# Attention and mixture of experts: the rows of negated maxima are sent by ScalarE instead of SyncE

### What is the reference?

```python
def _L0_attn_ref(x, w_attn, w_proj):
    qkv = x @ w_attn
    q, k, v = jnp.split(qkv, 3, axis=-1)          # 16 heads of 16
    ...
    att = jnp.einsum('bhqd,bhkd->bhqk', q, k) * scale
    att = jnp.where(causal[None, None, :, :], att, jnp.float32(-jnp.inf))
    att = jax.nn.softmax(att, axis=-1)
    y = jnp.einsum('bhqk,bhkd->bhqd', att, v)
    return y.transpose(0, 2, 1, 3).reshape(B, T, C) @ w_proj
...
x = x + _L0_attn_ref(_layernorm(x, axis=-1), L0_attn_w_attn, L0_attn_w_proj)
x = x + _L0_ffn_ref(_layernorm(x, axis=-1), ...)   # router, top 8 of 64 experts, gate/up/down
```

### Which lines change?

The DMAs that put a group's three kinds of rows into the Q stack are issued by ScalarE, right behind its copy into `npT` and a wait for that copy, instead of by SyncE at four places of its order. Bytes, buffers and semaphores of the rows are the same.

```diff
@@ block.sync, body
-                def negmax_rows(b, par, g):
-
-                    due(sp, s_npT, NG, b, g + 1)
-                    for n in range(3):
-                        sp.dma_start(Qs[par][KROWS + n:KROWS + n + 1, GH * g:GH * g + GH, :],
-                                     npT[GH * n:GH * n + GH, :]).then_inc(s_nrow[g], 16)
-
...
-                if on(-1):
-                    negmax_rows(i - 1, (rep - 1) % 2, 3)
...
-                if on(0):
-                    negmax_rows(i, rep % 2, 0)
...
-                if on(0):
-                    negmax_rows(i, rep % 2, 1)
...
-                if on(0):
-                    negmax_rows(i, rep % 2, 2)
-
@@ block.scalar, take, name == "npT"
                     due(act, s_np_mm, NG, b, k + 1)
                     act.activation(npT[:, :], job_b[0:3 * GH, 0:T], ACT.Copy).then_inc(s_npT, 1)
+                    due(act, s_npT, NG, b, k + 1)
+                    for n in range(3):
+                        act.dma_start(Qs[par][KROWS + n:KROWS + n + 1, GH * k:GH * k + GH, :],
+                                      npT[GH * n:GH * n + GH, :]).then_inc(s_nrow[k], 16)
```

### What does the profiler show before the change?

One profiled execution on the slowest core, in us unless ns is written; L12 is line 12 of the kernel. 1 busy time (PEld: TensorE's weight loads), 2 busy tenths in 40 slices (PEclk: granted clock), 3 DMA queues, 4 the chain that ended last, 5 costly groups with the idle time before them and its releaser, 6 DMA issues. The chain is left out here.

```text
span 854.9 us, 15073 instructions
## 1 busy us (share of the span) xinstructions
PE 604.1 (71%) x3810; PEld 361.6 (42%) x3810; DVE 502.9 (59%) x2127; ACT 363.6 (43%) x753; POOL 350.8 (41%) x537
## 2 busy tenths in 40 slices
PE   3388697897996996997996998515586566665400
PEld 1133244444544543544554454315475454454300
DVE  1486476676886885887896995762343333342322
ACT  2235474684684683684674776202121111111100
POOL 2523242252341341341341433005777676676700
PEclk9877799899998998998998999757777879878855
DMA  2657519329239149149167112125878777767489
GB/s 101 123 109 155 121 59 162 104 79 198 80 98 198 61 114 189 59 111 187 58 137 138 58 51 81 56 76 136 199 155 183 166 156 164 163 142 187 67 285 310
DMA packets 110493, 112.77 MB, mean 132 GB/s; under 512 B 6864, under 2 KB 108112, under 8 KB 110416
## 3 DMA queue, kind: packets, MB, share of 16 engines
q1 hardware_dynamic: 93088, 87.70, 43.1%
q0 software_dynamic: 12288, 18.88, 11.9%
q10 hardware_dynamic: 5040, 5.31, 1.8%
HBM read 72.42 MB, written 39.06 MB: 130 GB/s over the span
## 5 line engine op out<-in xcount | busy, mean ns | idle before, releaser
L845 DVE CUSTOM_DVE_ANT_0 junk<-ps_max,causal 128x512 bf16<-128x512 f32 (+3 forms) x512 | 226.5, 484 | 87.5 <-PE ps_max L670 83.7
L557 ACT ACTIVATE pT<-ps_exp 128x512 f32<-128x512 f32 x320 | 179.9, 593 | 110.7 <-PE ps_exp L686 109.3
L439 POOL TENSOR_SCALAR_AFFINE_SELECT pT<-pT 128x256 f32<-128x256 f32 (+1 forms) x320 | 117.4, 374 | 263.6 <-ACT pT L557 261.3
L686 PE MATMUL ps_exp<-Qs,Ks 99*128 99x512 bf16 (+3 forms) x512 | 127.4, 312 | 41.8 <-DMA Qs<-npT 40.6
L670 PE MATMUL ps_max<-Ks,Qs 96*128 96x512 bf16 (+3 forms) x512 | 129.9, 319 | 22.9 <-DMA Qs<-parts_d 11.5
L990 POOL DMA_INDIRECT acc_d<-ys,sidx x64 | 101.5, 1586 | 51.2 <-DVE gidx L1024 20.5
L701 PE MATMUL ps_pv<-pT,Va 128*32 128x512 f32 (+3 forms) x1024 | 100.7, 466 | 2.2 <-ACT oT L491 2.2
L670 PEld LDWEIGHTS ps_max<-Ks,Qs 96*128 96x128 bf16 x512 | 44.6, 101 | 125.7 <-DVE rowmax L845 47.1
L1117 PE MATMUL ps_x<-ident,xe 128*128 128x128 f32 x128 | 33.5, 351 | 76.7 <-DMA xe<-table_d,gidx 76.7
L1079 ACT ACTIVATE xeT<-ps_x 128x256 f32<-128x256 f32 x64 | 24.6, 384 | 144.1 <-PE ps_x L1117 144.1
L686 PEld LDWEIGHTS ps_exp<-Qs,Ks 99*128 99x128 bf16 x512 | 45.0, 100 | 73.1 <-issue 24.6
(11 more groups left out here) (103 smaller groups left out, 879.9 us busy)
## 6 DMA issues: line engine op xcount, KB each, us to landing
parts_d<-part SPq DMA_DIRECT2D x96, 128.0 KB
Ks<-parts_d SPq DMA_DIRECT2D x16, 384.0 KB, 5.5
Qs<-parts_d SPq DMA_DIRECT2D x16, 384.0 KB, 7.3
wg<-in_L_ffn_gate_proj_dram SPq DMA_DIRECT2D x16, 384.0 KB, 4.1
wu<-in_L_ffn_up_proj_dram SPq DMA_DIRECT2D x16, 384.0 KB, 5.6
wd<-in_L_ffn_down_proj_dram SPq DMA_DIRECT2D x16, 384.0 KB, 7.2
table_d<-row SPq DMA_DIRECT2D x8, 640.0 KB, 3.1
xa<-in_L_attn_x_dram SPq DMA_DIRECT2D x8, 512.0 KB, 12.6
```

The lines of the kernel that those rows point to most:

```text
L439: pool.affine_select(out=diag, in_=diag, compare_op=ALU.is_ge, fill=0.0, base=0, pattern=[[0, blocks], [1, P]], channel_multiplier=-1)\
L557: act.activation(dst, src, ACT.Exp, scale=SCALE).then_inc(s_exp, 1)
L686: mm = pe.matmul(ps_exp[n % 2][:, at:at + w], Ks[par][0:MROWS, h, P * kb:P * kb + P], Qs[par][0:MROWS, h, P * kb:T], start=True, stop=True)
L845: dve.tensor_tensor_reduce(junk[:, o:o + w], ps_max[n % MBANKS][:, at:at + w], causal[:, T - w:T], 1.0, 0.0, ALU.add, ALU.max, rowmax[:, q ...
```

### How fast was the old version?

| | |
|---|---|
| time, median of 3 runs (lowest to highest) | 858.61 us (850.58 to 859.28) |
| span of the profiled execution | 854.9 us |
| busy: PE / PEld / DVE / ACT / POOL | 604.1 / 361.6 / 502.9 / 363.6 / 350.8 us |
| busy from 350 to 410 us (about one attention batch): PE / DVE / ACT | 53.10 / 49.26 / 37.80 us of 60 |
| granted TensorE clock and busy share of the DMA engines in that stretch | 0.94, 0.57 |
| wait of TensorE's second pass for the rows (`Qs<-npT`) | 40.6 us, 9 times |

### What happened to the run time?

New time over old: 1.0224, so slower.

The changed kernel is slower: 875.46 us (median of 4 runs, 873.18 to 880.07) against 858.94 us before, a ratio of 1.0224 with a 95% interval of 1.0173 to 1.0275. The forecast was 845 us.

What follows compares the result with a forecast made beforehand. TensorE was taken to set the pace in attention; 858.6 - 21 (boundary waits) - 2 (smaller waits) + 10 (ScalarE's holds) = about 845 us, range 828 to 866.

Steps and rivals of the forecast that it cites:

- TensorE waits 40.6 us for the rows, nearly all in one place per batch: Attention, second-pass score matmuls: waits for negated maxima total 40.6 us, mostly 5 to 8 us at a new batch step's first fill.
- the rows pass the stack loads on ScalarE's queue and six waits of about 38 us go: Batch boundaries: rows on ScalarE's queue pass the twelve stack loads, removing six TensorE waits, about 38 us, not all gain.
- the next input `xa`, loaded behind the stacks, is the next thing VectorE waits for: Batch boundary: xa lands at about 277.4 us, VectorE stands waiting, blocking row maxima and so TensorE a few fills later.
- 21 us at the boundaries: Gain kept at batch boundaries after the wait for xa: 3.5 us each, 6 x 3.5 = 21 us.
- 2 us elsewhere: Gain from smaller waits: 2 us.
- only one per batch is exposed: ScalarE held about 2 us longer, 32 times; an exposed hold costs about 1.3 us, one counted per batch.
- 10 us in the sum: Loss from ScalarE's exposed holds, one per batch: 8 x 1.3 = 10 us.
- The other side named in the prediction: Every ScalarE hold stops TensorE: 32 x 1.3 = 42 us against 23, near 878 us; slower by over 1% had 0.20.

### Why was the prediction wrong?

**The main cause.** In each batch but the first the change holds ScalarE 2.0 to 2.5 us longer behind at least three of the four copies of negated maxima (the wait for the copy and three DMA issues of some 0.6 us). TensorE has only two banks for the scores whose exponentials ScalarE takes, and it stops for the hold about three times in every batch. Its wait for these exponentials is 28.8 us in 26 waits in the changed kernel, and 0.2 us before. With the rows left on SyncE and ScalarE held 2.1 us by small copies behind three of the four groups, the kernel lost 21.9 us; with these three groups' rows sent by ScalarE it lost 24.3 us. Against this loss stands a gain of 11.3 us, measured with the third group's rows alone (those needed at the batch boundary) sent by ScalarE. Together that is +13.0 us; the change measured +16.5 us.

**That TensorE waits 40.6 us for the rows, nearly all in one place per batch: right.** It read the right wait, and the change does shorten it, to 15.8 us.

**That the rows pass the stack loads on ScalarE's queue and six waits of about 38 us go: wrong in its size, and for the whole change nearly void.** The rows pass only the end of the twelve loads that SyncE issues for the next batch's stacks. With the third group's rows alone moved, they came 16.8 to 20.4 us after the first of these loads instead of 21.6 to 22.6 us (17.1 to 20.6 us with all rows moved, but in one DMA per group), 1.4 to 5.3 us ahead of the last load's landing, and the six waits fell from 38.4 to 19.8 us. In the whole change the holds make ScalarE's copies late: the rows were issued 8.8 to 11.4 us after the first load instead of 5.7 to 8.9 us with the third group alone, and came 20.3 to 22.1 us after it, from 1.3 us before to 0.3 us after the last load had landed. There 17.0 of the 22.6 us by which the six waits shrank are TensorE's later arrival, that is, loss that shows up as a shorter wait. From issue to TensorE's release the rows took 10.1 to 11.5 us in the changed kernel and 12.2 to 14.1 us before. Where no stack load was in flight, the second group's rows in the kernel before were there 3.2 us after issue (issued at 376.44 us, TensorE released at 379.67 us). The Trainium skill, page "DMA: Bandwidth & Descriptors", section "Issuing engines are not separate DMA queues", says that DMAs started by different engines end up on the same 16 DMA engines and interleave there. The 10.1 to 11.5 us on a queue of their own, against 3.2 us with no stack load in flight, agree with it. The same section of the Trainium skill says that issuing from several engines saves only the sequencer's time to start the DMA. Here the measurement differs a little: with the third group alone moved the rows were issued 1.2 us earlier on the mean of the six boundaries, counted from the first load, and came 2.9 us earlier.

**That the next input `xa`, loaded behind the stacks, is the next thing VectorE waits for, and takes back part of the gain: right, but the gain kept was mis-sized.** VectorE's wait for `xa` rose from 7.0 to 13.1 us, and to 23.5 us in the kernel with one DMA per group, where TensorE is early again. The prediction kept 21 us at the boundaries and 2 us elsewhere; the measured gain is 11.3 us.

**That a hold is about 2 us and an exposed one costs about 1.3 us, but only one per batch is exposed: the step that failed most.** The length was right. In the steady batches of the changed kernel TensorE's stops are about 1.3, 0.6 and 1.5 us for three of the four groups of heads. Only the hold of the group whose rows are needed at the batch boundary falls into a gap, where ScalarE waits for TensorE anyway: from the start of that copy to its next work it took 2.3 to 2.4 us before the change, and 2.5 to 2.6 us with it. So the term was 10 us in the sum and 24.3 us on the chip.

The stops alone do not make up these 24.3 us. In the profile with these three groups' rows on ScalarE, attention was 22.0 us longer: TensorE stood still 10.1 us more (29.3 us of stops for ScalarE, less 16.4 us of shorter waits for the rows and some smaller waits), and was busy 11.9 us more with the same 3005 matmuls. In one place of the changed kernel the clock shows how this can come about: right behind a 1.50 us stop that ended at 316.92 us the granted clock was 0.63 on the mean of 4.6 us, where the same work before ran at 1.00. The Trainium skill, page "TensorE: Matmul & The Clock Gate", Part 1, describes a clock gate that can pass half of the pulses, which gives 1.2 instead of 2.4 GHz. The trace agrees: behind this stop a pair of 256-column score matmuls took 0.63 us instead of 0.38 us. The last batch, which has no boundary wait to fill, shows the loss undiluted: 92 instead of 80 us for the same 555 matmuls, at a granted clock of 0.91 instead of 0.95.

**The other side named in the prediction,** every hold stopping TensorE at a price of 42 us against a gain of 23 us, 878 us in all, came within 3 us of the measured 875.46 us. That is luck, as both of its terms are too large (24.3 and 11.3 us measured) and the errors cancel.

**What is left open.** Why the rows need 10 us and more on a queue of their own was not tried, for example with the second half of the stack loads issued behind them. That the lowered clock makes the longer busy time is not shown: over the whole of attention the mean granted clock is 0.92 before, in the changed kernel and with the three groups' rows on ScalarE, and over the five batches ahead of the last it is higher in the changed kernel than before, 0.96 against 0.94.

### What carries over to other kernels?

A DMA issue is work for the engine that issues it: on an engine that feeds TensorE through two banks, three issues in a row (1.8 to 2.4 us here) are a stop, even when that engine is busy only two thirds of the time. Price the hold at each place from the timeline (next instruction before and after, and which TensorE instruction needs it two fills later), not from the busy share, and make it short: with one DMA per group instead of three the same move took 851.1 instead of 875.5 us. And when a small DMA is moved to another queue to pass large ones, measure its landing from a fixed event such as the first large load, not by the wait: here it came 2.9 us earlier when moved alone and 0.9 us earlier in the whole change, and most of the shorter wait was the waiting engine coming later. Move only the transfers that are waited for: the third group's rows alone gained 11.3 us.

### What did the runs show of the hardware?

- A DMA of 12 KB from twelve rows of `npT` held ScalarE 0.73 to 0.78 us to issue (the first of all 1.35 us), three of 4 KB each 1.80 to 2.41 us.
- Rows on ScalarE's queue, which carried nothing else in the batches, were there 10.1 to 12.2 us after issue when SyncE's stack loads were in flight. Issued 5.7 to 8.9 us after the first load they came 1.4 to 5.3 us before the last load had landed; issued 8.8 to 11.4 us after it, about together with the last load.
- Copies of 128x8 or 128x4 numbers follow one another on ScalarE every 0.10 us (22 of them in 2.19 us), though each is listed with 0.19 us. Eight of them, meant to hold ScalarE 1.8 us, held it 0.8 us.
